# Score blocks of tokens 8 apart, contiguous transposes of q and k, a transpose with the permutation, and a new order of the queues

**Trace summary.** The page is one execution under the profiler, slowest core; times in us unless marked ns, Lnnn a source line. Parts: engine busy times, 40 slices in busy tenths (PEclk is TensorE's granted clock), DMA queues, the critical chain, the costliest instruction groups (busy, mean ns, idle before and its releaser), DMA issues.

```text
span 161.4 us, 3623 instructions; the slowest of 8 cores (160.5 to 161.4 us)
## 1 busy us (share of the span) xinstructions
PE 151.7 (94%) x1426; PEld 140.9 (87%) x1426; DVE 87.2 (54%) x220; ACT 81.9 (51%) x152; POOL 84.1 (52%) x82
## 2 busy tenths in 40 slices
PE   6899979689999999999999999889999999999993
PEld 5568768579989999998998999779999999999992
DVE  6378985854977543673961454966233515313342
ACT  3154967875947992594389236172322303222420
POOL 5204499099389996877994955100422233333330
PEclk9999999999999999999999999999999999999999
DMA  6899999999700000000000000001000000000001
GB/s 85 208 304 309 297 265 295 268 281 276 240 3 4 0 0 6 0 0 4 0 0 4 2 0 4 0 27 40 4 0 0 0 4 0 0 0 4 0 0 65
DMA packets 6898, 12.10 MB, mean 75 GB/s; under 512 B 737, under 2 KB 1762, under 8 KB 6882
## 3 DMA queue, kind: packets, MB, share of 16 engines
q1 hardware_dynamic: 6738, 11.75, 25.6%
q10 hardware_dynamic: 144, 0.13, 0.2%
HBM read 11.36 MB, written 0.52 MB: 74 GB/s over the span
## 4 chain that ended last, share of the span: by engine, by line
PE 83%; DVE 5%; ACT 4%; DMA 4%; issue 2%; SPq 1%; DVEq 0%
PE hb L1193 38%; PE scores L1238 10%; PE y L1238 8%; PE scores L1036 5%; DMA w_att<-weights 4%; PE hb L1020 4%; PE ops L1132 2%; PE ops L1036 2%; PE scores L1101 2%; PE hb L1036 2%; PE y L1221 1%; PE scores L1221 1%; PE ops L1142 1%; PE ops L1045 1%; PE pa L1193 1%
## 5 line engine op out<-in xcount | busy, mean ns | idle before, releaser
L1193 PE MATMUL hb<-xt,w_hi 128*128 128x256 f32 x336 | 55.2, 286 | 0.0
L515 POOL TENSOR_TENSOR w_lo<-loaded,w_hi 128x512 fp32r<-128x512 f32 (+3 forms) x36 | 47.1, 1328 | 10.1 <-ACT w_hi L259 10.1
L533 POOL TENSOR_TENSOR g<-g,spread 128x512 f32<-128x512 f32 x21 | 27.1, 1289 | 47.6 <-ACT g L353 33.3
L1193 PEld LDWEIGHTS hb<-xt,w_hi 128*128 128x128 f32 x336 | 45.9, 189 | 0.5
L1193 PE MATMUL hb<-xt,w_lo 128*128 128x256 f32 x168 | 33.5, 280 | 0.0
L806 DVE TENSOR_TENSOR g_lo<-hb,g_hi 128x512 fp32r<-128x512 f32 (+1 forms) x25 | 16.7, 670 | 25.5 <-ACT g_hi L364 25.4
L353 ACT ACTIVATE g<-hb 128x512 f32<-128x512 f32 (+1 forms) x25 | 14.4, 576 | 25.8 <-PE hb L1193 16.9
L364 ACT ACTIVATE g_hi<-hb 128x512 fp32r<-128x512 f32 (+1 forms) x25 | 14.5, 579 | 24.6 <-PE scores L1238 10.5
L1193 PEld LDWEIGHTS hb<-xt,w_lo 128*128 128x128 f32 x168 | 25.8, 189 | 0.0
L800 DVE TENSOR_TENSOR hb<-hb,g 128x512 f32<-128x512 f32 x21 | 14.7, 698 | 19.9 <-POOL g L533 14.1
L259 ACT ACTIVATE w_hi<-loaded 128x512 fp32r<-128x512 f32 (+3 forms) x36 | 21.6, 642 | 0.0
(11 more groups left out here) (159 smaller groups left out, 246.2 us busy)
## 6 DMA issues: line engine op xcount, KB each, us to landing
loaded<-weights SPq DMA_DIRECT2D x33, 256.0 KB, 5.8
w_att<-weights SPq DMA_DIRECT2D x4, 256.0 KB, 6.0
loaded<-weights SPq DMA_DIRECT2D x1, 384.0 KB, 7.1
loaded<-weights SPq DMA_DIRECT2D x1, 368.0 KB, 7.0
loaded<-weights SPq DMA_DIRECT2D x1, 352.0 KB, 7.7
xs<-x SPq DMA_DIRECT2D x2, 128.0 KB, 2.9
xs<-x SPq DMA_DIRECT2D x1, 256.0 KB, 7.9
out<-xs SPq DMA_DIRECT2D x1, 256.0 KB, 2.2
```

The costliest lines, as they stand in the source:

```text
L515: tt(w_lo[:, piece_cols(k)], loaded[k][:], w_hi[:, piece_cols(k)].bitcast(F32), ALU.subtract).then_inc(piece_lo_p, 1)
L533: tt(gates_of(k)[0], gates_of(k)[0], spread[UNITS[k][1]][:].rearrange("p q t -> p (q t)"), ALU.mult).then_inc(scaled_done, 1)
L1193: last = mm(bank[:, q * PT:(q + 1) * PT], w[:, first:first + P], xt[p][:, part, k2, :], start=w is w_hi and part == 0 and k2 == 0, stop=w ...
```

**Old kernel.**

- median of 3 runs: 163.67 us (163.59 to 163.97)
- the profiled execution: 163.23 us, span 161.4 us
- granted TensorE clock: 1.0 in all 40 slices
- busy over the span: PE 94%, DVE 54%, POOL 52%, ACT 51%
- chain that ended last: PE 83%, DVE 5%, ACT 4%, DMA 4%, issue 2%
- PE busy, 0 to 10 us: 7.79 of 10.00 us
- PE busy, 10 to 20 us: 9.70 of 10.00 us
- PE busy, 20 to 30 us: 8.14 of 10.00 us
- PE busy, 30 to 40 us: 9.12 of 10.00 us
- PE busy, 40 to 60 us: 19.91 of 20.00 us
- PE busy, 60 to 100 us: 39.70 of 40.00 us
- PE busy, 100 to 120 us: 18.70 of 20.00 us
- PE busy, 120 to 161.4 us: 38.60 of 41.40 us

**Task.**

```python
def attention(x):                       # per token, over its 16 heads
    q, k, v = (layernorm(x) @ W_qkv) split into 3 x [16 heads, 16]
    scores = einsum("bshd,bsHd->bshH", q, k) / sqrt(16)
    return (softmax(scores) @ v) @ W_out + b_out
x = x + attention(x)                    # all float32, 256 channels
xt = layernorm(x)
weights, indices = gate(xt)             # sigmoid, 2 of 4 groups, 4 of 16 experts
y = sum over experts of (silu(xt @ W1) * (xt @ W3) * weight) @ W2      # I = 176
z = (silu(xt @ Ws1.T) * (xt @ Ws3.T)) @ Ws2.T                          # 352
x = x + y + z
```

**Patch.** Score blocks hold four tokens that are 8 apart (r = 0 to 3 at i + 8r). For tiles 0 and 1 the transposes of q and k write their output in the order of the input, and the products of `dots` read it with a step of 8 elements; `attended` reads its right side with a step of 4 elements. For tiles 2 and 3, and for v in all tiles, the output of the transpose is written with a step and read without one. The permutation is applied by a transpose instead of a matmul, once for each half of the channels. `n1_transposed(2)` writes to another bank. The queues of all four computing engines are put in another order: on TensorE tile 2's `n1_transposed` and `qk` stand ahead of tile 1's `projection` or right behind it, and `down(0)` stands behind `up(1, 1)`.

```diff
-        qkvt_of = [work[:, (3 + 3 * i) * BANK:(6 + 3 * i) * BANK].rearrange("p (s t h) -> p s t h", s=3, h=HEADS) for i in range(2)]
+        qkvt_of = [work[:, (3 + 3 * i) * BANK:(6 + 3 * i) * BANK].rearrange("p (s x) -> p s x", s=3) for i in range(2)]
+        by_stride = [q.rearrange("p s (x i) -> p s x i", i=PAD // GROUP) for q in qkvt_of]
+
+        def transposed_to(t, s):
+
+            to, eight = qkvt_of[t % 2][:, s], PAD // GROUP
+            if t >= TURNED_ON_TENSOR:
+                return to.rearrange("p (i r h) -> p h r i", i=eight, r=GROUP)
+            return to.rearrange("p (i h r) -> p h r i", i=eight, r=GROUP) if s == 2 else to.rearrange("p (h r i) -> p h r i", h=HEADS, r=GROUP)
...
-        n1t_at = [ops[:, t % 2 * D:t % 2 * D + D] for t in range(TILES)]
+        n1t_at = [ops[:, :D], ops[:, D:], pa[:, :D], ops[:, D:]]
...
-                vec.tensor_reduce(same[:], ident[:].rearrange("p (a r) -> p r a", r=GROUP), AX.X, ALU.add).then_inc(masked_v, 1)
+                vec.tensor_reduce(same[:], ident[:].rearrange("p (a r i) -> p r a i", a=4, r=GROUP), AX.XY, ALU.add).then_inc(masked_v, 1)
...
-                for z in range(2):
-                    half = slice(64 * z, 64 * z + 64)
-                    vec.tensor_copy(perm[:, half].rearrange("p (i u r) -> p i u r", u=2, r=GROUP),
-                                    ident[:, half].rearrange("p (u i r) -> p i u r", u=2, r=GROUP)).then_inc(permuted, 1)
+                for z in range(4):
+                    half, quarter = slice(64 * (z // 2), 64 * (z // 2) + 64), slice(32 * z, 32 * z + 32)
+                    vec.tensor_copy(perm[:, quarter].rearrange("p (r i u) -> p r i u", u=2, r=GROUP),
+                                    ident[:, half].rearrange("p (u j i r) -> p j r i u", u=2, j=2, r=GROUP)[:, z % 2]).then_inc(permuted, 1)
...
-                vec.transpose(qkvt_of[t % 2][:, s].rearrange("p t h -> p h t"), qkv[:, s]).then_inc(qkt_done, 1)
+                vec.transpose(transposed_to(t, s), qkv[:, s].rearrange("p h (r i) -> p h r i", r=GROUP)).then_inc(qkt_done, 1)
...
-                vec.transpose(qkvt_of[t % 2][:, 2].rearrange("p t h -> p h t"), qkv[:, 2]).then_inc(vtt_done, 1)
+                vec.transpose(transposed_to(t, 2), qkv[:, 2].rearrange("p h (r i) -> p h r i", r=GROUP)).then_inc(vtt_done, 1)
...
             def n1_transposed(t):
                 pe.wait_ge(n_out[0], t + 1)
-                if t % 2:
+                if t == 1:
                     pe.wait_ge(n1_sb, t)
-                if t >= 2:
+                if t == 3:
...
+            def four_of(t, quarter, s, i):
+
+                return by_stride[t % 2][quarter, s, :, i] if t < TURNED_ON_TENSOR else qkvt_of[t % 2][quarter, s, i * ROWS64:(i + 1) * ROWS64]
...
-                                quarter, four = slice(PAD * (j + b), PAD * (j + b) + PAD), slice(8 * i + 4 * u, 8 * i + 4 * u + 4)
+                                quarter = slice(PAD * (j + b), PAD * (j + b) + PAD)
                                 at = b * BANK + (2 * j + place) * ROWS64
-                                last = mm(scores_of[t][64 * half:64 * half + 64, at:at + ROWS64], qkvt_of[t % 2][quarter, 0, four, :],
-                                          qkvt_of[t % 2][quarter, 1, four, :], start=True, stop=True)
+                                last = mm(scores_of[t][64 * half:64 * half + 64, at:at + ROWS64], four_of(t, quarter, 0, 2 * i + u),
+                                          four_of(t, quarter, 1, 2 * i + u), start=True, stop=True)
...
-                    last = nc.tensor.transpose(att_ps[t][:, i * P:(i + 1) * P], qkvt_of[t % 2][:, 2, 8 * i:8 * i + 8, :], ident[:])
+                    last = nc.tensor.transpose(att_ps[t][:, i * P:(i + 1) * P], qkvt_of[t % 2][:, 2, i * P:(i + 1) * P], ident[:])
...
-                        last = mm(att_ps[t][half, at:at + ROWS64], vg[:, 4 * j + i, :], scoret[:, of:of + ROWS64],
+                        queries = scoret[:, of:of + ROWS64]
+                        if t < TURNED_ON_TENSOR:
+                            queries = queries.rearrange("p (h r) -> p r h", r=GROUP)
+                        last = mm(att_ps[t][half, at:at + ROWS64], vg[:, 4 * j + i, :], queries,
...
-                pe.wait_ge(permuted, 2)
+                pe.wait_ge(permuted, 4)
                 for k in range(KD):
-                    last = mm(at_t[:, k * P:(k + 1) * P], att[:, k * P:(k + 1) * P], perm[:], start=True, stop=True)
+                    last = nc.tensor.transpose(at_t[:, k * P:(k + 1) * P], att[:, k * P:(k + 1) * P], perm[:])
...
+                if t == 0:
+                    pe.wait_ge(n1_sb, 3)
...
@@ -1255,92 +1273,92 @@  (the order of TensorE)
                 filler(n)
             n1_transposed(0)
             filler(0)
+            qk(0, 0)
             n1_transposed(1)
-            qk(0, 0)
             qk(0, 1)
-            filler(1)
             values(0)
             bias_spread()
             dots(0)
+            v_grouped(0)
+            qk(1, 0)
+            qk(1, 1)
+            scores_turned(0, 0)
             values(1)
-            qk(1, 0)
-            v_grouped(0)
-            scores_turned(0, 0)
-            qk(1, 1)
             scores_turned(0, 1)
             attended(0, 0)
             attended(0, 1)
             dots(1)
             att_transposed(0)
-            v_grouped(1)
+            filler(0)
             projection(0)
             scores_turned(1, 0)
+            v_grouped(1)
             scores_turned(1, 1)
+            n2_transposed(0)
             attended(1, 0)
-            n2_transposed(0)
             attended(1, 1)
+            n1_transposed(2)
             up(0, 0)
+            att_transposed(1)
             up(0, 1)
-            att_transposed(1)
             projection(1)
+            qk(2, 0)
+            qk(2, 1)
             g_transposed(0)
+            n2_transposed(1)
+            values(2)
+            up(1, 0)
+            comb_spread(0)
+            up(1, 1)
             down(0)
-            n2_transposed(1)
-            comb_spread(0)
-            up(1, 0)
-            up(1, 1)
-            n1_transposed(2)
             up(2, 0)
-            qk(2, 0)
             g_transposed(1)
-            qk(2, 1)
-            down(1)
-            values(2)
+            dots(2)
+            n1_transposed(3)
             up(2, 1)
             comb_spread(1)
             up(3, 0)
-            dots(2)
+            down(1)
             up(3, 1)
-            n1_transposed(3)
+            v_grouped(2)
+            qk(3, 0)
             down(2)
-            v_grouped(2)
+            values(3)
             up(4, 0)
-            qk(3, 0)
             up(4, 1)
             attended(2, 0)
+            attended(2, 1)
             qk(3, 1)
             down(3)
...
@@ -367,106 +376,106 @@  (the order of ScalarE)
             exp_next()
             n1_out(0)
             qk_out(0, 0)
-            n1_out(1)
             qk_out(0, 1)
             values_out(0)
+            n1_out(1)
             bias_out()
             split_piece(0)
+            values_grouped(0)
+            qk_out(1, 0)
+            qk_out(1, 1)
+            softmax_exp(0, 0)
             values_out(1)
-            qk_out(1, 0)
-            values_grouped(0)
-            softmax_exp(0, 0)
-            qk_out(1, 1)
             softmax_exp(0, 1)
             split_piece(1)
             split_piece(2)
+            at_out(0)
             split_piece(3)
-            split_piece(4)
-            at_out(0)
-            values_grouped(1)
-            split_piece(5)
             x1_out(0)
             softmax_exp(1, 0)
-            split_piece(6)
+            values_grouped(1)
             softmax_exp(1, 1)
             n2_hi(0)
+            split_piece(4)
+            split_piece(5)
+            split_piece(6)
+            n1_out(2)
             split_piece(7)
+            router_exp(0)
+            at_out(1)
             split_piece(8)
-            router_exp(0)
+            split_piece(9)
             silu(0)
-            at_out(1)
-            split_piece(9)
+            x1_out(1)
+            qk_out(2, 0)
             split_piece(10)
+            n2_hi(1)
+            qk_out(2, 1)
...
@@ -822,20 +831,20 @@  (the order of VectorE)
             statistics(0, 0)
             moments(0, 0)
             centred(0)
+            variance(0, 0)
             statistics(0, 1)
             moments(0, 1)
-            variance(0, 0)
+            centred(1)
             variance(0, 1)
-            centred(1)
             qk_transposed(0, 0)
             qk_transposed(0, 1)
             v_transposed(0)
             maximum(0)
             shift(0, 0)
-            v_transposed(1)
             shift(0, 1)
             qk_transposed(1, 0)
             qk_transposed(1, 1)
+            v_transposed(1)
             divided(0, 0)
...
```

More of the change, by code:

```diff
@@ L382, in _ @@
             split_piece(2)
+            at_out(0)
             split_piece(3)
-            split_piece(4)
-            at_out(0)
-            values_grouped(1)
```

(244 more changed lines are left out.)

2 lines of the change are left out of this document (removed).

**Effect.** Change in run time: +0.5%.

| | before | after |
|---|---|---|
| median of 6 executions | 163.62 us (163.43 to 163.97) | 164.59 us (163.93 to 164.70) |
| ratio | | 1.005, 95% interval 1.0032 to 1.0067 |
| profiled execution, slowest span | 163.23 us, 161.4 us | 164.11 us, 162.3 us |
| PE busy | 94% | 96% |
| chain that ended last, PE share | 83% | 92% |

The change made the kernel 0.5% slower.

The account below looks back on a forecast made before the run. The prediction took TensorE to bound the kernel, with 83% of the chain that ended last. Its terms, -0.9 (permutation) - 1.3 (fills) - 0.4 (start) + 0.4 (stepped reads) = -2.2 us, gave 161.5 us, range 160.2 to 163.0 us.

Parts of the forecast that it names:

- A microsecond less of TensorE's work or idle time comes off the end: TensorE, matmul work or idle time before 40 us: each microsecond less shortens the kernel in full, unless another engine takes over.
- The permutation by a transpose saves 0.9 us: Permuting product in each tile: 0.45 us as four instructions, 0.22 us as a transpose pair; 0.9 us over four tiles.
- The new order fills 1.3 of 2.5 us of waits: TensorE before 40 us: tile 2's transposes, q and k products and a later down product fill 1.3 us of idle time.
- the listed waits: TensorE waits: 0.9 us for tile 1's score shift, 0.9 us before its projection, 0.7 us before the first down product.
- Contiguous transposes shorten the start by 0.4 us: Tile 0's q and k transposes: 708 instead of 1053 ns each, up to 0.7 us less latency, 0.4 us counted.
- Stepped reads cost 0.4 us: Score products of tiles 0 and 1 reading both operands with a step: 0.4 us allowed over two tiles, no row pricing it.
- the strongest way to the other side: Tiles 0 and 1: score products double (2.9 us more), attended products slow, fills bring only 0.5 us; about 164.6 us.

**Why the direction was missed: stepped operands were priced at 0.4 us and cost 5.9 us.**

The main cause of the measured outcome is that the products of tiles 0 and 1 read their operands with a step. With the same kernel, the same order of the queues and all operands contiguous, the time was 158.73 us instead of 164.59 us, 3% below the kernel before. So the change holds a gain of about 4.9 us and a loss of 5.9 us. In the old order of the queues the same swap, stepped for contiguous operands, took the time from 167.8 to 169.4 us down to 163.1 to 163.4 us.

The loss has two parts, which the spans of single cores tell apart (profiled executions):

- **The products themselves, about 3.3 us.** The 64 instructions of a tile's score products take 2.7 us instead of 1.5 us, and the 32 of the attended products 2.06 us instead of 1.44 us (tile 0) or 1.15 us (tile 1). That is 3.9 us in all, and shorter waits elsewhere give some of it back: a core without a clock fall took 159.5 or 159.8 us in the changed kernel, and 156.2 to 157.2 us with contiguous operands.
- **The granted clock, about 2.6 us on the core that counts.** Behind the stepped score products TensorE fell from the level of 2.4 GHz to that of 1.2 GHz for some microseconds; eight matmul instructions took 3.54 us where another core took 1.89 us. One fall costs a core 1 to 2 us (spans of 160.7 to 161.5 us beside 159.5 to 159.8 us), two cost 2.5 us or more (162.3 us; 162.1 to 162.9 us over all executions). Each core falls or doesn't fall from one execution to the next, but the time is that of the slowest of eight, and in all six executions the slowest had a mean clock of 0.979. With steps in tile 0 only (160.7 to 161.5 us) the falls of 20 to 28 us were gone; with none no core fell (0.997 or more); in the old order with steps they came too, on five of eight cores.

Point by point:

- *A microsecond less of TensorE's work or idle time comes off the end.* It held about for the stepped products: they took 3.9 us longer, and a core without a clock fall ended 3.3 us later. It didn't hold for the permutation: in the old order contiguous operands with the cheaper permutation moved the time by no more than 0.3 us (163.14 and 163.40 us beside 163.22 to 163.58 us), and the wait for ScalarE's copy behind it grew from 0.9 to 1.1 us.
- *The permutation by a transpose saves 0.9 us.* As work this was sized right: the products of the permutation took 2.5 us in the kernel before and 1.6 us as transposes, over the four tiles. But the time of the kernel hardly fell, so as a term of the sum it was too large.
- *The new order fills 1.3 of 2.5 us of waits.* The direction was right and the size too small. With contiguous operands the order alone is worth about 4.6 us (163.3 to 158.7 us). TensorE's idle time fell by 2.3 us (10.3 to 8.0 us): by 1.8 us between 20 and 40 us, where the forecast had looked for its 1.3 us, and by 0.8 us between 100 and 110 us, where it had counted nothing. TensorE's busy time fell too, from 151.1 to 149.2 us, with the same instructions. So the sum of the listed waits was no upper bound: tile 1's 32 attended products, for example, took 0.69 + 0.69 us in two halves in the old order and 1.15 us in one run in the new one.
- *Contiguous transposes shorten the start by 0.4 us.* They took 712 instead of 1050 ns, as said. Without them TensorE waited 0.2 us for a transpose. No run has contiguous transposes without stepped products, so their worth isn't measured by itself; that wait suggests some 0.2 us, and they were bought with the steps.
- *Stepped reads cost 0.4 us.* This is the step that failed: the term measured 5.9 us (less what the contiguous transposes save), of which the products are about 3.3 us and the clock 2.6 us. It was an allowance without a row behind it, while the rows themselves held a warning: VectorE's transpose with a stepped side took 1053 ns beside 708 ns for a contiguous one. The doubling that stood in the forecast as the strongest way to the other side, 2.9 us for the score products, is nearly what came (2 x 1.2 us). That its 164.6 us is the measured time is luck. Its own terms give more, 163.7 - 0.9 - 0.5 - 0.4 + 2.9 = 164.8 us before the attended products; and the fill was much larger than assumed there, while the clock, in no term of the forecast, took it back.

On the steps, the Trainium skill's page "SBUF — State Buffer", section "Door 1: The DMA port swizzle", says that SBUF is read in lines of 16 bytes and that every access that crosses to a new line pays. The steps here are 32 bytes (scores) and 16 bytes (attended), so that every element is in a new line, and the trace agrees: a score product went from 217 to 300 ns, a load from 133 to 216 ns, and an attended product, whose step is only 4 elements, from 222 to 296 ns. The same passage gives 4 float32 elements as a step that costs nothing; there the measurement decides otherwise. The changed kernel's contiguous score products of tile 2 kept their 1.48 us for 64.

On the clock, the page "TensorE: Matmul & The Clock Gate", section "What's actually happening", says that a monitor sets the clock to half or full by how busy TensorE has been. The two levels are as measured. If busy is read as the busy time of the trace, the measurement decides otherwise: TensorE was busy 3.85 and 3.94 of 4.00 us in the stretches ahead of the falls, and the kernel before, with waits of 0.9 us, only 3.1 to 3.2 of 4.0 us busy between 20 and 24 us and 2.4 to 3.0 us between 28 and 32 us, didn't fall. Here an engine with long stepped products lost the clock, and one that waited in the open didn't.

Which property of the stepped stretch brings the fall isn't settled. Dense products of the identity put between the stepped ones made the time 167.0 to 169.3 us and the falls longer, so plain filling isn't the answer. With only k stepped and the attended products contiguous (160.8 us) the falls still came, so score products with one stepped operand are enough for them. That the transpose and the tokens 8 apart have no cost of their own is shown only within about 0.2 us and with two executions. The transposes on TensorE don't bring the falls by themselves: the contiguous kernel has the same ones, and no fall.

**What to carry to other kernels.**

An operand's layout is paid for by every engine that touches it. A transpose written with a step costs VectorE 0.35 us, 0.7 us for q and k, while the same steps read by 64 small matmul instructions cost TensorE 1.2 us and can cost the clock as well; so put the step on the side that is off the critical path, and price a stepped read from a row (here 1.5 us became 2.7 us), never with an allowance. On a kernel of eight cores look at the span and clock of each core before the page: a cost that strikes a core only now and then can be in the metric every time, as it was here in six of six. And when a change bundles layout and order, time them apart: here 4.6 us of gain by the order lay hidden under 5.9 us of loss by the steps.

**What the runs showed of the hardware.**

- Stepped float32 operands of 32x64 products cost on both sides: the load went from 133 to 216 ns, the product from 217 to 300 ns. With only the moving side stepped 64 instructions took 2.43 us, with both 2.72 us, with none 1.5 us.
- Stepped products don't follow the granted clock: 16 of them took 0.79 us between instructions at the lower level and 0.78 us at the full one, while identity products took 1.22 and 0.70 us.
- The granted clock fell with TensorE busy for 94% or more of the 4 us stretch ahead, on some cores and not on others in the same execution (clocks of 0.979, 0.989 and 1.000), at a place that follows the stepped products.
- A dense float32 product (128x256, two instructions) that took 0.43 us to the next start in the kernel before took 0.63 us between the stepped ones, and didn't hold the clock: one core fell to a mean of 0.959.
- Two float32 128x128 transposes on TensorE are two instructions and take 0.22 us; the same permutation as two matmuls is four instructions and takes 0.45 us.
